# Packing two images' patch rows on 128 partitions in a ViT tower kernel: row tiles, quadrants, and one slot for the class rows

## The chip, the cores and the metric

The kernel runs on 1 core of one Trainium2 chip. The time is device microseconds (us) of an execution. An execution that was profiled also has a trace with a span, from the first to the last instruction that the profiler saw.

## The reference, cut to what matters

32 images of 3x128x128 are cut into 64 patches of 16x16 each and embedded in 64 features; a class token goes in front, so an image has L = 65 rows. Four blocks follow, each added to its input h and each fed with a layer norm of h:

```python
h = tok(x)                                  # patches @ Wp + position, class token in front
h = h + attention(layernorm(h))             # 8 heads, row i sees only rows j < i, row 0 gets none
# feed-forward: 8 experts for every row, mixed with weights that depend on the row's place l:
w = softmax(mean_over_images(u) @ Wr + br)  # (65, 8)
h = h + sum_e w[l,e] * (relu(bn(relu(bn(u@W1[e]))@W2[e])) @ Wo[e] + bo[e])
# state-space convolution over the 65 rows of an image, one kernel K of 65 taps a feature:
h = h + (causal_conv(K, u) + D * u)
# routing: each row goes to its best of 8 experts, 325 slots each, in order of row number;
e = argmax(softmax(u @ gate_w)); pos = rank of the row among the rows of its expert
h = h + (pos < 325) * prob * (relu(u @ w1[e] + b1[e]) @ w2[e] + b2[e])
```

The first row of an image, the class row, takes part in all blocks.

## The kernel before, in words

One Bass program; every engine has its own list of instructions and waits on semaphores, so the order in each engine's section of `build` is the order of the work. Products run on TensorE (PE), elementwise work on VectorE (DVE), copies out of PSUM and activations on ScalarE (ACT), the rest on GpSimd (POOL); SyncE (SP) issues most transfers.

**Layout.** `hh` (the stream) and `uu` (its norm) hold 65 partitions, one a row of the image (64 patches, then the class row), by 32 images by 64 features. Work goes by four groups of eight images (`G`, `GB`). `ut` is `uu` turned: features on partitions, written twice (partitions 0 to 63 and 64 to 127).

**Layer norm** (16 times: four blocks, four groups): eight statistics instructions (`bn_stats`, L666), two sums (L668, L669: `mean`), four small steps (L675 to L678: `var`) on DVE; `centre` (hh minus mean, L352) and `root` (a power, L359) on POOL; `scale` (L695) on DVE. `turn_norm` (L1143) turns the eight images on PE and `turned` copies them out on ACT.

**Start.** Four products that only keep PE busy (`keep_warm`, L1113), the position table, then for group 0 `embed` (L1126), `turn_tokens`, `tokens`, the norm, `keys` (L1154: two row tiles of 64 by 512) and the first `scores` (L1237: four quadrants of 64x64 by 256).

**Attention**: a loop over 16 pairs of images p; PE, ACT, DVE and POOL hand a pair to each other (`scores`, `rowmax`, `expo_`, `rowsum`, `norm` L366 on POOL, `turn_probs` L1249, `ptcopy`, `attend` L1260, `attended`), and the next groups' embedding and norms lie in between. In the same loop the convolution's kernel K is made: `roots`, `turn_roots`, and 24 small steps `at_roots` (L848 to L885) on DVE after the pairs.

**Feed-forward**: the 2080 columns of `ut` in five chunks of 6 or 7 images (`BCH`), two experts at a time: 20 steps of `layer1` (L1272, weights 65 by 128), `relu1` (L524, ACT), `layer2` (L1283, two experts' 64x64 on the diagonal of a 128x128 block), `relu2` (L534), `weigh` (L948, DVE: by the mixing weights `wb`), `layer3` (L1294), `mixed`, `turn_mixed` (L1306), `fed` (L957). The mixing weights come from `feature` (sums of `ut` over images), a product, a softmax and another product; POOL then adds the mixed output bias to hh (L411).

**Convolution**: K goes to DRAM as shifted windows and comes back as `toep`, 65 by 64 by 65 (L299 to L303). 64 products of 64x32 (L1414), eight adds into hh (L999). The class row's own product with K is done by DVE on one partition (L993, L994).

**Routing**: the fourth norm, `turn_last` (L1428), `gate` (L1435), then for each half of the images `choice` (L1035 to L1052) and `places` on DVE with running counts from PE (`queue`). ACT copies rows into `up`, the table that is scattered: 128 partitions by 16 pairs by 130; the class rows get there by transfers (`uc`). POOL scatters the table in 16 indirect transfers and one for the class rows (L441, L446), SP gathers the slots, PE, ACT and DVE run the eight experts, and POOL scatters 24 tiles to the output (L455).

## Time and profile before

| | us |
|---|---|
| median of 3 runs | 284.98 (283.48 to 291.26) |
| the profiled execution | 283.17 |
| its span | 281.4 |
| PE busy | 188.8 (67%) |
| DVE busy | 196.9 (70%) |
| POOL busy | 129.4 (46%) |
| ACT busy | 102.1 (36%) |

Busy times are sums of the durations of an engine's instructions; no engine is busy throughout, so the table alone does not say what bounds the kernel: each stage has to be read for itself. The profiled execution took 1.8 us more than its span, and lies 1.8 us below the median. PEclk is the clock that TensorE was granted, as a share of 2.4 GHz: 0.50 is 1.2 GHz.

### The profile page before, as it was taken

To read this page: it belongs to the slowest core of one execution; us is meant where nothing else is said; L and a number is where in the kernel's file an instruction comes from. 1 tells how busy PE (TensorE), PEld (TensorE's weight loads), DVE (VectorE), ACT (ScalarE), POOL (GpSimd) and SP (SyncE) were. 2 spreads that over 40 slices of the span, in tenths; PEclk is the share of its full clock that TensorE was granted. 3 is DMA by queue.
4 is the path that set the end of the run, shared out by engine and by line. 5 is a ranking of instruction groups with operands and counts; after the bars stand their busy time and mean duration, and the time that the engine had idled before them with its cause. 6 is when DMAs were issued, how large, how long until landed. Compare 5 with 4: busy or idle time off the path is not lost.

```text
span 281.4 us, 4551 instructions
## 1 busy us (share of the span) xinstructions
PE 188.8 (67%) x1621; PEld 115.7 (41%) x1621; DVE 196.9 (70%) x566; ACT 102.1 (36%) x201; POOL 129.4 (46%) x124
## 2 busy tenths in 40 slices
PE   5594779598789776699989997812751007998700
PEld 3352224344344544365434546712651005766600
DVE  4858726959999999989594679899868100499820
ACT  2332545316556434359656656013241000332000
POOL 4213403464374945513191118507805772067773
PEclk9777879869979999779999999855555557999555
DMA  7995000000000020000019493004000113300000
GB/s 262 411 382 207 0 0 2 0 2 0 3 0 3 3 96 2 2 0 1 0 26 127 70 185 99 2 0 78 0 4 28 53 40 107 103 5 13 22 16 16
DMA packets 16091, 16.69 MB, mean 59 GB/s; under 512 B 12038, under 2 KB 14729, under 8 KB 15491
## 3 DMA queue, kind: packets, MB, share of 16 engines
q1 hardware_dynamic: 14405, 14.69, 19.8%
q0 software_dynamic: 1376, 1.43, 1.8%
q8 instruction: 13, 0.21, 0.3%
q10 hardware_dynamic: 288, 0.27, 0.3%
q14 instruction: 9, 0.07, 0.1%
...
## 4 chain that ended last, share of the span: by engine, by line
DVE 31%; PE 25%; issue 16%; POOL 16%; DMA 6%; ACT 3%; POOLq 1%; SPq 1%; DVEq 0%
POOL out L455 6%; DVE bst L666 5%; PE ps L1126 4%; POOL expert_slots L441 4%; DMA rx<-in_x 3%; PE ps L1272 3%; POOL lrs L359 3%; PE ps L1154 3%; DVE lsqd L676 3%; DVE rv L948 3%; POOL rx L366 2%; PE ps L1283 2%; DVE rs L744 2%; PE ps L1294 2%; DVE uu L695 2%
## 5 line engine op out<-in xcount | busy, mean ns | idle before, releaser
L352 POOL TENSOR_TENSOR uu<-hh,lmean 65x512 f32<-65x512 f32 x14 | 14.7, 1053 | 52.6 <-DVE lmean L669 41.5
L366 POOL TENSOR_TENSOR rx<-rxt,rc 128x512 f32<-128x512 f32 x16 | 18.0, 1129 | 36.1 <-DVE rc L827 36.1
L455 POOL DMA_INDIRECT out<-rv x24 | 23.1, 961 | 19.9 <-DVE rv L1095 14.1
L359 POOL TENSOR_TENSOR lrs<-lvs,expo 65x8 f32<-65x8 f32 (+1 forms) x15 | 28.6, 1910 | 7.1 <-DVE lvs L678 7.1
L1113 PE MATMUL ps<-c_sb 128*128 128x256 f32 x44 | 13.5, 473 | 19.4 <-DMA expert_slots<-rx,ixs 15.9
L441 POOL DMA_INDIRECT expert_slots<-rx,ixs x16 | 15.9, 991 | 13.9 <-DVE ixs L1073 9.3
L1102 DVE TENSOR_SCALAR rz<-ps 128x336 f32<-128x336 f32 x8 | 4.0, 500 | 22.9 <-PE ps L1472 22.9
L1272 PE MATMUL ps<-utf,rs 128*128 128x390 f32 (+1 forms) x40 | 19.8, 580 | 0.0
L1113 PEld LDWEIGHTS ps<-c_sb 128*128 128x128 f32 x44 | 10.4, 243 | 21.4 <-issue 16.1
L1249 PE MATMUL ps<-c_sb,rx 128*128 128x128 f32 x64 | 11.3, 304 | 11.3 <-POOL rx L366 11.3
L524 ACT ACTIVATE rv<-ps,bna 128x390 f32<-128x390 f32 (+1 forms) x20 | 13.9, 697 | 12.3 <-PE ps L1272 12.0
L666 DVE BATCH_NORM_STATS2 bst<-hh 65x6 f32<-65x64 f32 x128 | 17.6, 206 | 0.4
L948 DVE TENSOR_TENSOR rv<-rv,wb 128x390 f32<-128x390 f32 (+1 forms) x20 | 15.2, 809 | 3.3 <-PE ps L1294 3.1
L1283 PE MATMUL ps<-rv,rs 128*128 128x390 f32 (+1 forms) x40 | 17.3, 514 | 0.1
L643 ACT COPY rz<-ps 64x336 f32<-64x336 f32 x8 | 3.5, 432 | 34.2 <-PE ps L1464 34.1
L514 ACT COPY rxt<-ps 128x512 f32<-128x512 f32 x16 | 9.4, 587 | 15.7 <-PE ps L1249 15.6
L816 DVE TENSOR_REDUCE mx<-ps 128x8 f32<-128x512 f32 x16 | 10.8, 674 | 5.8 <-PE ps L1237 5.6
L534 ACT ACTIVATE rv<-ps,bna 128x390 f32<-128x390 f32 (+1 forms) x20 | 14.0, 698 | 2.0 <-DVE rv L948 1.3
L1249 PEld LDWEIGHTS ps<-c_sb,rx 128*128 128x128 f32 x64 | 7.3, 150 | 17.6 <-POOL rx L366 14.4
L1260 PE MATMUL ps<-rv,rxt 128*64 128x64 f32 x256 | 12.3, 245 | 3.3 <-ACT rxt L514 3.0
L1260 PEld LDWEIGHTS ps<-rv,rxt 128*64 128x64 f32 x256 | 10.0, 153 | 10.4 <-ACT rxt L514 9.0
L1154 PE MATMUL ps<-utf,mm_ 64*128 64x512 f32 x32 | 11.5, 816 | 3.7 <-ACT utf L478 3.6
...
## 6 DMA issues: line engine op xcount, KB each, us to landing
...
kernel_windows<-kx SPq DMA_DIRECT2D x1, 1024.0 KB, 11.7
rxt<-kernel_windows SPq DMA_DIRECT2D x1, 1024.0 KB
...
```

What stands on the lines that cost most here:

```text
L359: po.tensor_tensor(lrs[:, v, 0], lvs[:, v, 0], expo[0:L, 0:GB * n], ALU.pow).then_inc(ln_pow, 1)
L366: po.tensor_tensor(pp[p % 2].rearrange("p (h j) -> p h j", h=NH), sx[p % 3].rearrange("p (h j) -> p h j", h=NH), rc[:, p % 3].unsqueeze(2) ...
L441: po.indirect_dma_start(out=slots, out_offset=bass.IndirectOffsetOnAxis(ap=ixs[:, c:c + 1], axis=0), in_=up[:, c, :], in_offset=None, boun ...
L455: po.indirect_dma_start(out=tokens_out, out_offset=bass.IndirectOffsetOnAxis(ap=row, axis=0), in_=xb[0:SP, k, D:2 * D], in_offset=None, bo ...
L666: m = ve.bn_stats(bst[:, i, b, :], hh[:, GB * g + b, :])
L948: ve.tensor_tensor(h2w[k % 4][:, 0:nb * L].rearrange("p (b l) -> p b l", b=nb), h2[k % 8][:, 0:nb * L].rearrange("p (b l) -> p b l", b=nb) ...
L1113: pe.matmul(bank(b, 256), ident, c128[:, 0:256], start=True, stop=True)
L1154: m = pe.matmul(bank(key_bank(g, k) + q), mm_[D * q:D * q + D, k].rearrange("p r f -> p (r f)"), grp(utk, g)[D * q:D * q + D, :, 0:D], sta ...
L1249: m = pe.transpose(bank(6, 128, 128, 128 * j), pp[p % 2][:, 128 * j:128 * j + 128], ident)
L1260: m = pe.matmul(ps[D * a:D * a + D, 7, D * (p % 4):D * (p % 4) + D], pt[p % 2][:, 128 * j + D * a:128 * j + D * a + D], vv[:, 2 * p + a, j ...
L1272: pe.matmul(bank(k % 2, nb * L), w1r[:, 2 * a:2 * a + 2, :].rearrange("p e h -> p (e h)"), ut[:, b0:b0 + nb].rearrange("p b l -> p (b l)") ...
L1283: pe.matmul(bank(2 + k % 2, n), w2f[:, k % EP, :], h1[k % 2][:, 0:n], start=True, stop=True).then_inc(l2_done, 1)
```

## The change

**Layout.** `hh` and `uu` become 128 partitions by 17 slots by 64: slots 1 to 16 hold a pair of images each, patches of one in partitions 0 to 63, of the other in 64 to 127; slot 0 holds the class rows. A group of eight images is four slots (five for group 0). A norm so has four or five statistics instructions, and its elementwise steps 256 or 320 columns on 128 partitions where there were 512 on 65. Copies of class columns: the class token is the same for all images until the convolution, so `ut` gets one column for it, broadcast.

**Feed-forward.** Patches alone: `utf` is 64 features by 2048 columns. Eight units (a group of 512 columns by four experts): `layer1` is two row tiles of 64 rows, `layer2` four quadrants of 64x64, `layer3` two column tiles as before. The class row is one column and goes its own way (`first_row`, in three parts between the units).

**Convolution.** Only a 64x64 window a feature, loaded twice (both halves of the partitions); 128 products of 64x64 weights by 16 columns in two quadrants. The class row's part of the patches' result is one table `tconv`, added by POOL; four adds write the sum straight into `up`, from which the fourth norm reads and into which it writes.

**Routing** works on 9 and 8 slots, 72 and 64 columns on 128 partitions, instead of 128 columns on 65; the class rows' places get a product and six steps of their own (`first_places`).

**Moved.** `at_roots` goes from DVE to POOL, into the attention loop after pairs 13, 15 and 16. The sum over images for the mixing weights goes from DVE to PE (16 accumulating products). For the blocks 3 and 4 subtraction and scaling are one DVE instruction a slot and `centre` goes from POOL. PE gets 4 + 1 + 9 more `keep_warm` products ahead of `embed(0)`, 4 ahead of the first `turn_norm`, and 10 where there were 12 ahead of the convolution.

```diff
-KW = D + L + 1
-BCH = [(0, 7), (7, 7), (14, 6), (20, 6), (26, 6)]
+KW = D + L
+UNITS = 2 * G
+HB = PAIRS // 2
...
-        hh = sb("hh", [L, B, D])
-        uu = sb("uu", [L, B, D])
+        hh = sb("hh", [128, NS, D])
+        uu = sb("uu", [128, NS, D])
...
+            sp.dma_start(kd.rearrange("m h l -> h m l"), windows).then_inc(kd_out, 16)
+            sp.wait_ge(kd_out, 16)
+            sp.wait_ge(pv_done, PAIRS)
+            for a in range(2):
+                sp.dma_start(toep[D * a:D * a + D, :, :], kd).then_inc(t_in, 16)
...
+                if p in ROOTS:
+                    at_roots(ROOTS.index(p))
...
+                else:
+                    for j in range(s.start, s.stop):
+                        o = NS * kind + j
+                        m = ve.tensor_scalar(normed(kind)[:, j, :], stream(kind)[:, j, :], lmean[:, o, :], lrs[:, o, :],
+                                             ALU.subtract, ALU.mult)
+                    m.then_inc(ln_u, 1)
...
-            keep_warm(4, 4)
+            keep_warm(4, 8)
             pe.wait_ge(tok_in, 16)
...
+            keep_warm(4, 9)
             pe.wait_ge(wp_in, 16)
             embed(0)
...
+                for r in range(2):
+                    pe.matmul(bank(r), w1q[D * r:D * r + D, s, :], utf[D * r:D * r + D, 512 * g:512 * g + 512],
+                              start=True, stop=True).then_inc(l1_done, 1)
...
+                for r in range(2):
+                    for a in range(2):
+                        c = a ^ r
+                        m = pe.matmul(ps[D * c:D * c + D, 2 + r, :], w2q[D * a:D * a + D, 2 * (k % 2) + r, :],
+                                      h1[k % 2][r][D * a:D * a + D, :], start=True, stop=True)
+                    m.then_inc(l2_done, 1)
...
+                for h in range(16 * q, 16 * q + 16):
                     for a in range(2):
-                        h = 16 * q + 8 * a + j
-                        m = pe.matmul(ps[D * a:D * a + D, q, B * j:B * j + B], toep[:, h, 0:NPOS], uu[:, :, h],
-                                      start=True, stop=True)
+                        m = pe.matmul(bank((2, 3, 5, 7)[q], PAIRS, 128, PAIRS * (h % 16))[D * a:D * a + D],
+                                      toep[D * a:D * a + D, h, :], uu[D * a:D * a + D, 1:NS, h], start=True, stop=True)
```

The order on three engines. First POOL at the end of attention. Before (L366 is `norm`, L374 the bias, L352 and L359 `centre` and `root`, L411 the output bias):

```order
L366 TENSOR_TENSOR rx<-rxt,rc 128x512 x3
L374 TENSOR_TENSOR hh<-hh,bub 65x512
L366 TENSOR_TENSOR rx<-rxt,rc 128x512 x3
L352 TENSOR_TENSOR uu<-hh,lmean 65x512
L359 TENSOR_TENSOR lrs<-lvs,expo 65x8
L352 TENSOR_TENSOR uu<-hh,lmean 65x512
L359 TENSOR_TENSOR lrs<-lvs,expo 65x8
L411 TENSOR_TENSOR hh<-hh,bow 65x512 x4
```

The same place in the change (L388 `norm`, L397 the bias, L405 and L421 `at_roots`, L374 `centre`, L381 `root`):

```order
L388 TENSOR_TENSOR rx<-rxt,rc 128x512 x3
L397 TENSOR_TENSOR hh<-hh,bub 128x256
L388 TENSOR_TENSOR rx<-rxt,rc 128x512
L405 TENSOR_TENSOR rs<-rs 65x64 x8
L421 TENSOR_TENSOR rs<-rs 65x64
L374 TENSOR_TENSOR uu<-hh,lmean 128x256
L381 TENSOR_TENSOR lrs<-lvs,expo 128x4
L388 TENSOR_TENSOR rx<-rxt,rc 128x512 x2
L405 TENSOR_TENSOR rs<-rs 65x64 x10
```

Nine steps of `at_roots`, a `centre` and a `root` now stand between the probabilities of pair 13 and those of pair 14; the rest of `at_roots` follows pair 15.

PE in the feed-forward, two of 20 steps and a turn before (L1272, L1283, L1294 the three layers, L1306 the turn):

```order
L1272 MATMUL ps<-utf,rs 128x390
L1283 MATMUL ps<-rv,rs 128x390
L1294 MATMUL ps<-rv,rs 64x455 x2
L1272 MATMUL ps<-utf,rs 128x390
L1283 MATMUL ps<-rv,rs 128x390
L1306 MATMUL ps<-c_sb,rv 65x64 x7
```

Two of eight units and the end in the change (L1301, L1314, L1327, L1339 the same four; L1460 and L1464 the class row's products):

```order
L1301 MATMUL ps<-utb,rs 128x512 x2
L1314 MATMUL ps<-rv,rs 64x512 x4
L1327 MATMUL ps<-rv,rs 64x512 x2
L1314 MATMUL ps<-rv,rs 64x512 x4
L1327 MATMUL ps<-rv,rs 64x512 x2
L1460 MATMUL ps<-c_sb,uu 64x1
L1339 MATMUL ps<-c_sb,rv 128x64 x4
L1327 MATMUL ps<-rv,rs 64x512 x4
L1464 MATMUL ps<-c_sb,kfirst 128x64 x2
L1339 MATMUL ps<-c_sb,rv 128x64 x4
```

A unit is two, four and two products of 512 columns; the second layer of the last unit has the turn of group 1 and the class row's products behind it.

DVE around the convolution before (L993, L994 the class row; L999 the adds; L666 statistics):

```order
L695 TENSOR_TENSOR uu<-uu,lrs 65x512
L682 TENSOR_TENSOR uu<-hh,lmean 65x512
L695 TENSOR_TENSOR uu<-uu,lrs 65x512
L993 TENSOR_TENSOR rv<-uu,rxt 1x2048
L994 TENSOR_TENSOR hh<-hh,rv 1x2048
L999 TENSOR_TENSOR hh<-hh,ps 64x32x8 x8
L666 BN_STATS bst<-hh 65x6 x8
```

And in the change (L733 scaling, L1000 to L1004 the class row's tables, L1011 the adds, L705 statistics):

```order
L1000 COPY tconv<-ps 128x64
L1001 COPY kzero<-ps 128x64
L1003 TENSOR_TENSOR kzero<-kzero,uu 128x64
L1004 TENSOR_TENSOR rx<-hh,kzero 128x64
L733 TENSOR_SCALAR uu<-hh,lmean,lrs 128x64 x4
L1011 TENSOR_TENSOR rx<-hh,ps 128x16x16 x4
L705 BN_STATS bst<-rx 128x6 x5
```

The two instructions on one partition are gone, four adds stand for eight, and they write the routing table (`rx` is its buffer).

## Rows read from the trace of the kernel before

**Rows 1.** Windows by stage: start:end and length in us, busy us (instructions), clock, DMA.
```profile
0.00:31.80 31.80, 19.03 (x129) 10.88 (x130) 20.40 (x72) 9.75 (x15) 11.50 (x19) 0.79 0.73 279
31.80:111.80 80.00, 62.81 (x784) 33.80 (x784) 66.18 (x151) 36.63 (x66) 38.06 (x37) 0.91 0.03 10
111.80:139.40 27.60, 24.38 (x144) 13.87 (x142) 22.85 (x75) 17.11 (x31) 8.31 (x7) 0.88 0.00 1
139.40:178.70 39.30, 35.05 (x177) 18.23 (x175) 29.33 (x85) 21.70 (x44) 19.67 (x15) 1.00 0.59 91
...
212.90:281.40 68.50, 30.38 (x166) 23.07 (x166) 29.24 (x92) 7.51 (x19) 39.82 (x41) 0.67 0.15 41
```

**Rows 2.** Timeline of the start: start us, length us, engine, line, operation, count.
```profile
3.50 3.65 PE L1113 MATMUL ps<-c_sb 128*128 128x256 f32 x8 [3.50 <-DMA c_sb<-in_c]
...
11.09 5.39 PE L1126 MATMUL ps<-rx,wp 128*64 128x256 f32 x24 [3.05 <-DMA rx<-in_x]
...
18.23 2.81 PE L1126 MATMUL ps<-rx,wp 128*64 128x256 f32 x24
...
26.76 3.79 PE L1154 MATMUL ps<-utf,mm_ 64*128 64x512 f32 x8 [1.49 <-ACT utf L478]
```

**Rows 3.** Timeline, PE: products in four quadrants and in two row tiles.
```profile
64.68 0.66 PE L1237 MATMUL ps<-rz,utf 64*64 64x256 f32 x8
...
67.20 1.13 PE L1154 MATMUL ps<-utf,mm_ 64*128 64x512 f32 x4 [0.85 <-ACT utf L478]
```

**Rows 4.** Groups by form: busy us, mean ns of one, idle before.
```profile
L359 POOL TENSOR_TENSOR lrs<-lvs,expo 65x8 f32<-65x8 f32 x14 | 25.5, 1820 | 6.6 <-DVE lvs L678 6.6
...
L695 DVE TENSOR_TENSOR uu<-uu,lrs 65x512 f32<-65x512 f32 x10 | 7.0, 695 | 1.8 <-POOL lrs L359 1.7
...
L403 POOL TENSOR_TENSOR bna<-s_sb,expo 128x4 f32<-128x4 f32 x2 | 2.0, 1006 | 0.0
...
L380 POOL TENSOR_TENSOR rz<-rz 128x252 f32<-128x252 f32 x1 | 0.6, 612 | 0.0
```

**Rows 5.** Timeline, POOL: the probabilities of pairs 14 and 15.
```profile
115.95 2.04 POOL L366 TENSOR_TENSOR rx<-rxt,rc 128x512 f32<-128x512 f32 x2 [3.15 <-DVE rc L827]
```

**Rows 6.** Timeline: the first weighing beside POOL's bias, and one alone.
```profile
139.42 6.11 POOL L411 TENSOR_TENSOR hh<-hh,bow 65x512 f32<-65x512 f32 x4 [9.07 <-DVE bow L938]
...
139.45 4.96 DVE L948 TENSOR_TENSOR rv<-rv,wb 128x455 f32<-128x455 f32 x3
...
151.82 1.04 DVE L948 TENSOR_TENSOR rv<-rv,wb 128x390 f32<-128x390 f32 x2 [1.77 <-PE ps L1294]
```

**Rows 7.** Groups by form: ACT's first activation, in two widths.
```profile
L524 ACT ACTIVATE rv<-ps,bna 128x390 f32<-128x390 f32 x12 | 8.1, 676 | 9.5 <-PE ps L1272 9.5
...
L524 ACT ACTIVATE rv<-ps,bna 128x455 f32<-128x455 f32 x8 | 5.8, 730 | 2.8 <-PE ps L1272 2.5
```

**Rows 8.** Timeline of the convolution: class row, products, adds.
```profile
178.69 3.96 DVE L993 TENSOR_TENSOR rv<-uu,rxt 1x2048 f32<-1x2048 f32 x1
...
178.71 5.20 PE L1414 MATMUL ps<-uu,rxt 65*64 65x32 f32 x128 [1.38 <-DVE uu L695]
...
184.99 3.56 DVE L999 TENSOR_TENSOR hh<-hh,ps 64x256 f32<-64x256 f32 x8
```

**Rows 9.** Windows of one us inside the convolution.
```profile
179.00:180.00 1.00, 1.00 (x42) 1.00 (x40) 1.00 (x1) 0.00 (x0) 0.89 (x1) 1.00 0.00 0
182.00:183.00 1.00, 1.00 (x24) 1.00 (x23) 0.96 (x2) 0.00 (x0) 0.00 (x0) 0.50 0.00 0
```

**Rows 10.** Timeline, DVE: one norm's first and last step, the first choice.
```profile
191.64 1.10 DVE L666 BATCH_NORM_STATS2 bst<-hh 65x6 f32<-65x64 f32 x8
...
193.65 0.17 DVE L678 TENSOR_SCALAR lvs<-lsqd 65x8 f32<-65x8 f32 x1
...
202.28 0.29 DVE L1035 TENSOR_REDUCE rs<-ps 65x16 f32<-65x128 f32 x1
```

**Rows 11.** DMA issues: KB each, median us from issue to landing.
```profile
kernel_windows<-kx SPq DMA_DIRECT2D x1, 1024.0 KB, 11.7
```

More of the change, by code:

```diff
@@ L434, in _ @@
+            po.wait_ge(tc_cp, 2)
+            po.wait_ge(ln_u, 3 * G)
+            h = hh[:, 1:NS, :]
+            po.tensor_tensor(h, h, tconv[:, :].unsqueeze(1).broadcast_to([128, PAIRS, D]), ALU.add).then_inc(tc_add, 1)
+            for g in range(G):
+                root(3, g)
             po.wait_ge(z_out, 16 * NE * SC // ZR)
@@ new lines, in _ @@
+            turned(1, 2)
+            relu1(2)
+            relu2(1)
+            relu1(3)
+            relu2(2)
+            turned(1, 3)
+            sc.wait_ge(rt_max, 1)
+            sc.activation(rt[:, 8:16], bank(5, NE, L, D), ACT.Exp, bias=rt[:, 0:1],
+                          accum_out=rt[:, 1:2]).then_inc(rt_exp, 1)
+            relu1(4)
+            relu2(3)
+            for k in range(5, UNITS + 4):
+                if k < UNITS:
+                    relu1(k)
+                if k <= UNITS:
+                    relu2(k - 1)
+                if k % 2 and k <= UNITS + 3:
+                    mixed((k - 5) // 2)
@@ L964, in _ @@
+            for k in range(UNITS + 4):
+                if k < UNITS:
                     weigh(k)
-                if k == 2:
-                    ve.memset(toep[0:D, :, D:L], 0.0).then_inc(t_zero, 1)
+                if k == 1:
                     ve.wait_ge(kx_done, 1)
@@ L1396, in _ @@
                         pe.wait_ge(ut_cp, 2 * (G + i))
-                    turn_norm(G + i)
+                    turn_norm(1, i)
             pe.wait_ge(sub_ok, PAIRS)
             pe.wait_ge(pt_cp, PAIRS)
-            for k in range(2, STEP3[-1] + 2):
-                experts(k)
-            pe.wait_ge(r2_ok, EP * len(BCH))
-            keep_warm(2, 12)
+            turn_norm(1, 2)
+            layer1(2)
+            layer2(1)
+            first_row(1)
+            layer1(3)
+            layer2(2)
@@ new lines, in _ @@
+            first_row(2)
+            turn_norm(1, 3)
+            for j in range(PAIRS):
+                m = pe.matmul(bank(5, D, D), uu[:, 1 + j, :], ident2, start=(j == 0), stop=(j == PAIRS - 1))
+            m.then_inc(ft_done, 1)
+            pe.wait_ge(ft_ok, 2)
+            pe.matmul(bank(5, NE, L, D), feat[:, :], wra[:, :], start=True, stop=True).then_inc(lg_done, 1)
+            layer1(4)
+            pe.wait_ge(w_ok, 1)
+            pe.transpose(bank(5, L, NE, 128), rt[:, 16:24], ident[0:L, 0:L]).then_inc(wtt_done, 1)
```

1055 lines of the change are left out of this document (538 added, 517 removed).

## The prediction, made before the result was known

> **What bounds the kernel now.** I read the windows by stage first. They show that no engine bounds the whole: from the start to 31.8 us loads and a 1.2 GHz TensorE (granted clock 0.79 in the mean), in attention DVE (66.18 us busy of 80) and PE (62.81) together, then 27.6 us of hand-overs, then PE (35.05 of 39.3 in the feed-forward), and after 212.9 us POOL, 39.82 of 68.5 [rows 1]. So each stage gets a sum of its own. The timelines and the groups by form then give the price of one instruction of each kind, among them the two tilings that the change uses throughout and this kernel already uses once each [rows 3]. A trace's "x" counts two passes for each float product. The sum is made against the profiled execution (283.17 us, span 281.4); the median of the runs is 1.8 us higher.
>
> **Start (31.8 us): gain 1.4, bounds -3 and +3.** `keep_warm`: four products of 256 columns took 3.65 us, 0.91 each, at 1.2 GHz [rows 2]. 18 of them (4+4, 1, 9) now stand before `embed(0)`. That group before ran 5.39 us from 11.09, at 1.2 GHz for most of it, the next one 2.81 us at 2.4 [rows 2]. If the clock rises after the first eight or nine of them, the rest take 0.46 and `embed(0)` starts near 15.1, takes 2.81 and ends at 17.9, against 16.5 (11.09 + 5.39): 1.4 late. If it does not rise, it starts near 20.7 and ends at 26. What follows gains: one token add for two, five statistics for eight (0.137 each by 1.10 for eight [rows 10], 0.4), half the columns in `scale` (0.695 for 512 [rows 4]), a power over 5 columns for 8, and `keys` at 2.4 GHz, twice 1.13 [rows 3] for 3.79 [rows 2]. That is some 2.8 in all.
>
> **Attention to 111.8 (80 us): gain 5, bounds 2 and 7.** Pairs are as before. Five norm blocks save four statistics (0.55) and half of `scale` (0.35): 4.5 us of DVE, of which its busy share (0.83) counts, 3.7. The power falls from 1.82 to 1.01 us [rows 4], and the adds and copies in these blocks have half the columns; I take 1.3 for both.
>
> **Pair 13 to the first weighing (27.6 us): loss 1.3, bounds -5 and +3.** POOL did the probabilities of pair 14 at 115.95 [rows 5]. Now nine `at_roots` steps, a `centre` and a `root` stand before them. No row has a 65x64 step on POOL; a 128x252 one took 0.61 [rows 4], an upper bound; I take 0.4, so 3.6, and 0.6 and 1.0 for the other two, plus one instruction of probabilities, 1.04: 6.2 against 4.15, which is 2 late, and DVE, PE and ACT behind these probabilities wait for it. Then DVE no longer does `at_roots` and the sums over images; PE pays for the sums (16 products) and for `first_row`, and the weighing table on DVE now comes ahead of the first weighing. I take 0.7 as the net gain. If a small step costs the least that a row shows (0.17 on DVE [rows 10]) POOL is even; if 0.61, it is 4 late.
>
> **Feed-forward (39.3 us to 28.7): gain 10.6, bounds 3 and 15.** A unit needs on PE two row tiles of 512, 1.13 [rows 3]; four quadrants of 512: at 256 these took 0.66 together [rows 3], and one product of 256 alone takes 0.46 at 2.4 GHz (half of 0.91), so 0.92 + 0.2 = 1.1; two column tiles 1.1; with the turns 3.5. ACT: 676 ns at 390 columns and 730 at 455 [rows 7] give 0.83 ns a column, 777 ns at 512; four are 3.1. So PE and ACT are nearly in balance, at 3.5 us a unit; eight units are 28 us, of which layer 1 of four and layer 2 of three stand before the first weighing. The first weighing runs beside POOL's bias, where three took 4.96 us instead of 1.56 (three at 0.52) [rows 6]: 2.0 for it. Then seven pairs of activations and a copy, 11.5, up to the second layer of unit 7. The tail is a chain: layers and turn 2.6, the rest on DVE in its order: add and mean/variance of group 1, 2.0; weighing 1.4; scaling and the class row's tables 1.1; PE 0.9; add and moments of group 2, 2.0; scaling 0.6; group 3, 2.0, power 1.1, scaling 0.6. That is 14.3; with 0.9 of waits the stage is 28.7. The eight statistics (1.10) become four (0.55) and six small steps remain, 1.04 in sum (191.64 + 1.10 to 193.65 + 0.17 less idle time) [rows 10]. 39.3 before had 35.05 of PE [rows 1], and 3 is what remains if the waits of the tail double.
>
> A group of quadrants costs 0.2 us more than one product alone, and a unit changes its tiling three times; that is 0.6 in my 3.5. The Trainium skill (TensorEngine Tiling (Array Packing), Key Properties) speaks against such a stage: it says that a change of the tiling mode, not merely of the tile, drains TensorE. The row agrees in sign. Without any price for it PE's unit would be 2.9, ACT's 3.1 would set the pace, and the sum would end near 254.
>
> **Convolution (9.9 us to 8): gain 1.9, bounds -2 and +5.** DVE's class row went ahead of the adds, 178.69 to 184.99 [rows 8]; it is gone. PE had 128 products in 5.20 us [rows 8]: 42 products and 40 loads in a microsecond at 2.4 GHz, 24 and 23 at 1.2 [rows 9]. Now 256 (two passes of 128) with 16 columns: in turn 6.1 us at 2.4 GHz, 10.7 at 1.2, 4.4 if the two row groups overlap by half and a little. Since the clock halved within this stage before, I take 7.5, and 0.45 for the last add (3.56 / 8 [rows 8]).
> The Trainium skill (TensorE: Matmul & The Clock Gate, LDWEIGHTS) lets a load take its columns divided by 1.2, in nanoseconds, whatever the rows. For 64 columns that is 53, and the stage would take 14 us by it (an estimate). The rows have 25, and they decide.
>
> **Routing to the first scatter (24.3 us to 15.8): gain 8.5, bounds 5 and 10.** A norm of four slots is 1.6 us of DVE (0.55 + 1.04) and 0.6 of scaling, with no `centre` on POOL between. The last of four blocks reaches the first choice 8.6 us after the adds, where it was 13.6 (188.6 to 202.28 [rows 10]). From there 10.7 us to the first scatter become 7.2: 72 and 64 columns instead of 128 and no row copies on ACT.
>
> **Scatter and experts (68.5 us): 0, bounds -1 and +1.** POOL's transfers and the experts stay [rows 1].
>
> Sum: 1.4 + 5 - 1.3 + 10.6 + 1.9 + 8.5 = 26.1. The span becomes 255.3, and with the 1.8 around it the time **257 us**. If the stages' bounds are independent, their half widths add in squares to about 8.
>
> **Rivals.**
> *TensorE at 1.2 GHz in the feed-forward.* The clock was 1.00 there, 0.88 and 0.91 before it [rows 1]. With PE waiting for ACT more often it could fall, as it did in the convolution [rows 9]. A unit then costs PE 6.3 instead of 3.5: over the seven units after the first weighing 20 us, 277; over half of them 267. For it: PE's busy share falls from 0.89. Against it: ACT is nearly as long, so PE's gaps are short. 0.10.
> *The windows come late.* The convolution kernel now goes to `toep` in two loads of 1 MB behind the write, which took 11.7 us before [rows 11]. `at_roots` ends near 139 by my sum, the write near 151; at the rate of the start's loads, 279 GB/s [rows 1], 2 MB take 7.5, so 159, before the convolution needs them at 163. If each load is as slow as the write and they share nothing, 175: 12 late, 269. 0.08.
> *The tiles take turns* (the change does not do what it says, and the slower side). Quadrants and row tiles on one half of the array each take as long as a whole one. Then a unit is 2 + 4 + 2 products of 0.91 at 2.4 GHz, 7.3 instead of 3.5: over seven units 24 us of the gain are gone, 281; at 1.2 GHz 14.6 a unit, over 307. It is slower than before from about 37 us of added PE time on, that is when some 40% of this serial work meets 1.2 GHz. Against it: four quadrants took 0.66 where in turn it would be 1.8 [rows 3]. 0.03.
> *Little gain*: POOL's steps and DVE's waits in the front eat most of the 10.6 and 8.5, 280 to 285. 0.04.
> *Convolution loads in turn at 1.2 GHz*: 256 at 43 ns [rows 9], 11.1 + 0.45 where I have 8, 260.6. 0.05, inside the range. By the Trainium skill's rule on loads cited above it would be 263.
> *More than forecast*: the packed norms free DVE in attention fully, and PE overlaps more, below 246. 0.05.
> The forecast has the remaining 0.65, 246 to 265.
>
> **Range and chances.** From 246 (under it 0.05) to 270: above it lie the worse half of the clock rival, the turns and the little gain, 0.12. A measurement tells 2% (5.7 us) from no change. Faster than 279.3: all but the turns, the little gain and a tenth of the clock case, 0.92; same 0.06, with a third of the turns; slower than 290.7 0.02, their rest.
>
> **What would show it.** Start: `embed(0)` at 2.4 GHz, ending near 18. The first probabilities of pair 14 about 2 us later than their new pair 13 alone would give. A unit at 3.5 us with layer 2's four quadrants near 1.1; a unit over 6 with clock 0.50 is the clock rival, and quadrants near 3.6 the turns. In the chain of waits no DMA before the convolution; a wait on the windows there is the second rival. First scatter near 187, end near 255. Wrong would I be if DVE's small steps, whose cost does not fall with the columns, hold the stages: then the moments after the convolution stay at 3 us a block, and the first scatter comes after 195.

## The result: half of the forecast gain

The change took 271.46 us (269.61 to 281.31, four runs) against 285.28 before: a ratio of 0.952, interval 0.944 to 0.960. That is faster, as forecast, but 13.6 us of span where 26.1 were forecast, and just outside the range (246 to 270). One thing has to be known for the numbers below: in some executions of most versions, and in all four of `tail_filler`, the experts' products run at 1.2 GHz to the end, and from the first to the last scatter it is then 72.5 us instead of 63.5; so edits ahead of that are judged by their own stretch of the trace, and the times given below are those of the other executions.

The profiled execution took 269.61 us (span 267.8). By stage, in us; the limits are the first scores, the probabilities of pair 13, the first weighing, the first product of the convolution, the end of its last add and the first scatter:

| stage | before | forecast | after |
|---|---|---|---|
| start | 31.8 | 30.4 | 29.0 |
| attention | 80.0 | 75.0 | 70.7 |
| pair 13 to first weighing | 27.6 | 28.9 | 29.4 |
| feed-forward | 39.3 | 28.7 | 40.15 |
| convolution | 9.9 | 8.0 | 10.7 |
| routing | 24.3 | 15.8 | 19.7 |
| scatter and experts | 68.5 | 68.5 | 68.1 |

The windows by stage of the changed kernel, with the columns of [rows 1]:

```profile
0.00:29.00 29.00, 21.72 (x162) 15.37 (x163) 18.00 (x65) 9.74 (x15) 9.73 (x19) 1.00 0.82 307
29.00:99.73 70.73, 56.72 (x767) 31.09 (x767) 60.52 (x130) 36.33 (x65) 31.30 (x36) 1.00 0.03 10
99.73:129.13 29.40, 23.36 (x209) 12.90 (x209) 14.74 (x51) 18.29 (x32) 14.54 (x31) 0.88 0.00 1
129.13:169.28 40.15, 33.79 (x148) 17.58 (x146) 27.64 (x89) 13.29 (x20) 15.15 (x14) 0.79 0.50 112
169.28:180.01 10.73, 10.26 (x257) 10.15 (x256) 1.68 (x4) 0.00 (x0) 0.56 (x1) 0.70 0.02 3
180.01:199.69 19.68, 12.03 (x54) 9.90 (x54) 14.18 (x80) 2.68 (x5) 4.20 (x5) 0.50 0.15 28
199.69:267.80 68.11, 30.38 (x183) 22.83 (x183) 28.47 (x97) 7.27 (x17) 39.70 (x41) 0.68 0.15 42
```

Against [rows 1] the clock is the sign to read: 1.00 where it was 0.79 and 0.91, but 0.79 in the feed-forward, where it was 1.00. There it was 0.50 twice, from 129.3 to 136.1 us and from 156.6 to 166.8. PE is busy in the stage for 33.79 us, nearly the 35 of before; 16.4 of them lie in these two pieces, so that at 2.4 GHz throughout it would be some 26 (an estimate: 33.79 less half of 16.4).

PE's timeline of the changed kernel from the first weighing to the convolution (L1362 class row, L1327 and L1301 layers 3 and 1, L1314 layer 2, L1339 turn, L1464 class products, L1135 filling, L1480 convolution):

```profile
129.39 1.97 PE L1362 MATMUL ps<-rs,c2w 128*128 128x64 f32 x8
...
131.90 1.98 PE L1327 MATMUL ps<-rv,rs 128*64 128x512 f32 x4
133.81 2.08 PE L1301 MATMUL ps<-utb,rs 64*128 64x512 f32 x4
...
142.07 1.13 PE L1301 MATMUL ps<-utb,rs 64*128 64x512 f32 x4
143.12 1.09 PE L1314 MATMUL ps<-rv,rs 64*64 64x512 f32 x8
144.15 1.08 PE L1327 MATMUL ps<-rv,rs 128*64 128x512 f32 x4
...
155.96 0.66 PE L1464 MATMUL ps<-c_sb,kfirst 64*128 64x64 f32 x4 [4.68 <-DVE kfirst L989]
156.54 1.97 PE L1339 MATMUL ps<-c_sb,rv 128*128 128x64 f32 x8
158.44 1.98 PE L1327 MATMUL ps<-rv,rs 128*64 128x512 f32 x4
161.10 1.97 PE L1339 MATMUL ps<-c_sb,rv 128*128 128x64 f32 x8 [0.69 <-ACT rv L607]
162.86 6.49 PE L1135 MATMUL ps<-c_sb 128*128 128x256 f32 x20
169.28 10.26 PE L1480 MATMUL ps<-uu,rxt 64*64 64x16 f32 x256
```

A unit at 142 us is 1.13 + 1.09 + 1.08, as [rows 3] promised. But the same layers take 1.98 and 2.08 at 131.90 and 133.81, and ACT waits for them:

```profile
135.98 1.45 ACT L590 ACTIVATE rv<-ps,bna 128x512 f32<-128x512 f32 x2 [3.02 <-PE ps L1301]
```

From 156.54 on a turn and layer 3 again take 1.97 and 1.98, behind a gap of 4.68 us in which PE waited for `kfirst` from DVE. On DVE, ahead of that, and on POOL beside it:

```profile
151.61 1.29 DVE L958 TENSOR_TENSOR rv<-rv,wb 128x512 f32<-128x512 f32 x2
153.20 2.32 DVE L733 TENSOR_SCALAR uu<-hh,lmean,lrs 128x64 f32<-128x64 f32 x4 [0.30 <-POOL lrs L381]
...
155.62 0.28 DVE L989 TENSOR_SCALAR kfirst<-kx,ucol 64x128 f32<-64x128 f32 x1
```
```profile
151.78 1.39 POOL L381 TENSOR_TENSOR lrs<-lvs,expo 128x4 f32<-128x4 f32 x1 [5.83 <-DVE lvs L716]
153.29 1.90 POOL L492 MEMSET utb<- 1x2176 f32 x1
```

The scaling (L733) of 0.98 us took 2.32 beside POOL's memset; the column behind it, `kfirst`, is what PE waits for, and layer 3 of unit 7 stands behind that wait in PE's order, though its input was weighed by 152.9.

### The profile page after: what moved, and what is told of

It is laid out like the page before. It is cut to its first block, busy times and chain, and to the rows that moved or that the text cites. A ratio compares the mean times of both kernels' runs of the same rounds, so it can differ in the third digit from the quotient of the medians.

```text
span 267.8 us, 4709 instructions
## 1 busy us (share of the span) xinstructions
PE 188.2 (70%) x1774; PEld 119.8 (45%) x1774; DVE 165.2 (62%) x512; ACT 87.6 (33%) x154; POOL 115.2 (43%) x143
## 4 chain that ended last, share of the span: by engine, by line
PE 41%; DVE 19%; POOL 14%; issue 13%; ACT 7%; DMA 3%; POOLq 1%; SPq 0%; DVEq 0%; ACTq 0%
PE ps L1135 7%; POOL out L521 6%; PE ps L1148 4%; PE ps L1480 4%; PE ps L1301 4%; POOL expert_slots L508 3%; PE ps L1505 3%; PE ps L1327 3%; PE ps L1314 2%; POOL rx L388 2%; DVE rs L783 2%; PE ps L1339 2%; DVE rxt L859 2%; DVE mx L855 2%; POOL lrs L381 2%
## 5 line engine op out<-in xcount | busy, mean ns | idle before, releaser
L1135 PE MATMUL ps<-c_sb 128*128 128x256 f32 x76 | 23.8, 478 | 18.9 <-DMA expert_slots<-rx,ixs 15.4
L381 POOL TENSOR_TENSOR lrs<-lvs,expo 128x4 f32<-128x4 f32 (+1 forms) x16 | 18.2, 1140 | 42.7 <-DVE lvs L716 42.7
L388 POOL TENSOR_TENSOR rx<-rxt,rc 128x512 f32<-128x512 f32 x16 | 17.2, 1080 | 35.2 <-DVE rc L866 35.2
L521 POOL DMA_INDIRECT out<-rv x24 | 23.1, 962 | 19.7 <-DVE rv L1117 13.6
L1135 PEld LDWEIGHTS ps<-c_sb 128*128 128x128 f32 x76 | 18.1, 246 | 22.2 <-issue 15.5
L508 POOL DMA_INDIRECT expert_slots<-rx,ixs x16 | 15.7, 982 | 14.5 <-DVE ixs L1087 10.3
L958 DVE TENSOR_TENSOR rv<-rv,wb 128x512 f32<-128x512 f32 x16 | 13.1, 944 | 4.8 <-PE ps L1327 3.1
L855 DVE TENSOR_REDUCE mx<-ps 128x8 f32<-128x512 f32 x16 | 10.8, 674 | 6.0 <-PE ps L1262 6.0
L783 DVE RECIPROCAL rs<-rs 128x260 f32<-128x260 f32 x8 | 13.9, 1742 | 0.0
L590 ACT ACTIVATE rv<-ps,bna 128x512 f32<-128x512 f32 x16 | 11.6, 773 | 7.0 <-PE ps L1301 7.0
L599 ACT ACTIVATE rv<-ps,bna 128x512 f32<-128x512 f32 x16 | 11.6, 777 | 5.3 <-DVE rv L958 4.4
L1548 PE MATMUL ps<-rz,rx 65*128 65x336 f32 x32 | 11.8, 470 | 1.8 <-DVE rz L1124 1.6
L1558 PEld LDWEIGHTS ps<-rxt,rz 128*112 128x112 f32 x96 | 11.7, 194 | 2.7 <-issue 1.4
L666 ACT COPY utb<-ps 64x512 f32<-64x512 f32 (+1 forms) x4 | 2.4, 605 | 31.2 <-PE ps L1497 31.2
L1558 PE MATMUL ps<-rxt,rz 128*112 128x64 f32 x96 | 11.6, 276 | 1.2 <-DVE rz L1124 1.2
## 6 DMA issues: line engine op xcount, KB each, us to landing
rx<-in_x SPq DMA_DIRECT2D x3, 1536.0 KB, 12.1
expert_slots<-rxt SPq DMA_DIRECT2D x8, 170.6 KB, 17.1
```

The costliest lines, as they stand in the source:

```text
L381: po.tensor_tensor(lrs[:, v, 0], lvs[:, v, 0], expo[:, 0:wide(g)], ALU.pow).then_inc(ln_pow, 1)
L388: po.tensor_tensor(pp[p % 2].rearrange("p (h j) -> p h j", h=NH), sx[p % 3].rearrange("p (h j) -> p h j", h=NH), rc[:, p % 3].unsqueeze(2) ...
L508: po.indirect_dma_start(out=slots, out_offset=bass.IndirectOffsetOnAxis(ap=ixs[:, c:c + 1], axis=0), in_=up[:, c + 1, :], in_offset=None, ...
L521: po.indirect_dma_start(out=tokens_out, out_offset=bass.IndirectOffsetOnAxis(ap=row, axis=0), in_=xb[0:SP, k, D:2 * D], in_offset=None, bo ...
L783: ve.reciprocal(g_inv[:, v], g_inv[:, v]).then_inc(g_recip, 1)
L855: ve.tensor_reduce(mx4, raw, X, ALU.max).then_inc(mx_ok, 1)
```

## The experiments

The stretches of the changed kernel's versions, each from its one trace, in us (from first scores to pair 13; pair 13 to first weighing; first weighing to layer 2 of unit 7; first weighing to convolution; convolution to last add; last add to first scatter):

| kernel | attention | front | to unit 7 | feed-forward | convolution | routing |
|---|---|---|---|---|---|---|
| changed kernel | 70.7 | 29.4 | 17.1 | 40.15 | 10.7 | 19.7 |
| tail_filler | 70.8 | 29.4 | 17.1 | 37.1 | 11.0 | 19.7 |
| class_late | 72.5 | 29.2 | 17.2 | 35.3 | 12.6 | 19.7 |
| roots_late | 72.4 | 28.4 | 17.2 | 40.6 | 10.8 | 19.7 |
| ports | 72.4 | 29.1 | 19.0 | 49.3 | 10.2 | 19.7 |
| ports_one | 71.6 | 29.4 | 17.7 | 41.1 | 11.5 | 19.7 |
| conv_route_fill | 70.7 | 29.4 | 17.1 | 40.15 | 13.3 | 17.7 |
| experts_warm | 73.1 | 28.4 | 17.1 | 40.2 | 10.6 | 19.7 |
| start_cold | 73.3 | 28.5 | 17.2 | 40.5 | 10.8 | 19.7 |
| stats_thrice | 74.7 | 29.4 | 17.1 | 40.1 | 10.8 | 19.9 |
| front_fill | 71.7 | 29.5 | 14.8 | 37.4 | 11.5 | 19.7 |
| no_conv_warm | 72.5 | 29.2 | 17.2 | 38.7 | 14.3 | 19.7 |
| combined | 72.4 | 28.4 | 17.8 | 35.0 | 11.8 | 19.7 |
| combined_warm | 71.7 | 27.7 | 19.1 | 37.5 | 10.2 | 19.7 |
| best | 71.9 | 27.1 | 15.7 | 32.9 | 11.9 | 19.7 |

**The tail of the feed-forward: clock or order.** `tail_filler`:

```diff
+                    pe.wait_ge(r2_ok, 2 * UNITS)
+                    keep_warm(3, 9)
                     pe.wait_ge(uc_cp, 1)
```

> The changed kernel with nine more products of 256 columns on PE where it waits for the class row's table at the end of the feed-forward (4.7 us idle, after which the granted clock was 0.50). Theory 'clock': the clock stays at 1.00 through the last turns and layer 3, the last turn takes 1.1 us instead of 1.97, layer 3 of unit 7 1.1 instead of 1.98, and the convolution starts near 165.9 instead of 169.3; time 3 to 4 us below the changed kernel's. Rival 'order': the tail is a chain of waits and DVE's steps, in which the clock hardly counts: less than 1 us.

PE's timeline of this kernel:

```profile
151.37 4.15 PE L1135 MATMUL ps<-c_sb 128*128 128x256 f32 x18
...
156.72 1.10 PE L1339 MATMUL ps<-c_sb,rv 128*128 128x64 f32 x8
157.75 1.08 PE L1327 MATMUL ps<-rv,rs 128*64 128x512 f32 x4
159.52 1.10 PE L1339 MATMUL ps<-c_sb,rv 128*128 128x64 f32 x8 [0.69 <-ACT rv L607]
...
166.38 10.52 PE L1482 MATMUL ps<-uu,rxt 64*64 64x16 f32 x256 [1.38 <-DVE uu L733]
```

The gap is filled, the clock stays up, the turns are back to 1.10, and the stretch is 3.1 us shorter: the clock theory, as expected.

`class_late` moves the block of the class products (L1464) behind `turn_mixed(G - 1)`:

> The changed kernel with the class row's two products on PE placed behind the last turn, where they stood ahead of the turn of group 2 and of layer 3 of unit 7. Theory 'order': these two no longer wait for the column that DVE makes behind its scaling (155.6 us); layer 3 of unit 7 runs near 153 instead of 158.4, the convolution starts near 164.4 instead of 169.3, and the time falls by 4 to 5 us. Theory 'clock' adds that PE's gap is then under 2 us and the clock stays at 1.00 there. Rival: something else on DVE is late (the scaling beside POOL's memset) and takes the wait's place; under 1.5 us.

```profile
155.73 1.08 PE L1327 MATMUL ps<-rv,rs 128*64 128x512 f32 x4 [0.66 <-DVE rv L958]
157.49 1.10 PE L1339 MATMUL ps<-c_sb,rv 128*128 128x64 f32 x8 [0.69 <-ACT rv L607]
...
159.31 4.58 PE L1135 MATMUL ps<-c_sb 128*128 128x256 f32 x20
167.09 12.15 PE L1479 MATMUL ps<-uu,rxt 64*64 64x16 f32 x256 [3.19 <-DVE uu L733]
```

Layer 3 of unit 7 waits 0.66 us, for the weighing; the stretch is 4.9 us shorter, just as expected, with the clock at 1.00 from 138.4 us to the convolution. But the fillers (L1135) now end at 163.9, PE is idle for 3.2 us, and the convolution takes 12.6 us instead of 10.7: 1.9 given back. The time, 266.2 and 270.0 us, fell by less than the expected 4 to 5.

**POOL beside DVE.** `ports` drops L478's four adds, adds the bias in the turn and moves both memsets behind `tc_add`:

```diff
-                    m = pe.matmul(bank(6 + g % 2, D, 128, D * j), y3[g % 2][:, 128 * j:128 * j + 128], ident2,
-                                  start=True, stop=True)
+                    pe.matmul(bank(6 + g % 2, D, 128, D * j), y3[g % 2][:, 128 * j:128 * j + 128], ident2,
+                              start=True, stop=False)
+                    m = pe.matmul(bank(6 + g % 2, D, 128, D * j), wtd[:, 0, :], bof[:, :], start=False, stop=True)
```

> The changed kernel without POOL's four adds of the mixed output bias beside the first weighings (the bias is added by PE, one short product a slot behind the turn, into the same sums) and with POOL's two memsets moved behind the add of the class row's table. Theory 'contention': the first four weighings, which took 4.62 us beside POOL, take 2.6; the scaling of group 1, which took 2.32 us beside the memset, takes 0.98; the convolution comes 3 to 4 us earlier than with the changed kernel. Rival: the activations and the half clock set the pace there and the wait for the class column stays behind DVE's weighings: under 1.5 us.

The contention went (the first four weighings took 2.49 us, the scaling 0.98) and the stretch grew by 9 us (279.7 to 280.7 us in all), since my own edit cost more than it saved. Part of PE's first turn:

```profile
143.41 0.43 PE L1331 MATMUL ps<-c_sb,rv 128*128 128x64 f32 x2
143.77 0.43 PE L1333 MATMUL ps<-bof,wtd 8*128 8x64 f32 x2
144.13 0.43 PE L1331 MATMUL ps<-c_sb,rv 128*128 128x64 f32 x2
```

Each short product over 8 partitions costs 0.36 us from start to start, and so does each of the turn's now, where four took 1.10: a turn is 2.9 us, at 1.2 GHz 4.9. `ports_one` puts one bias product of 256 columns ahead of the four:

> As the kernel in which PE adds the mixed output bias and POOL's memsets come late, but with the bias of a group as one product of 256 columns ahead of the four of the turn, where each of the four had a short one behind it and a turn took 2.9 us instead of 1.1. Theory 'alternation': a product over 8 partitions between products over 128 costs far more than its columns, so with one change a turn takes 1.5 to 1.7 us, and from the first weighing to the convolution it is 36.5 to 38.5 us, where the changed kernel has 40.15 and the one with four short products 49.3. Rival: the extra products themselves cost; a turn takes 2 us or more and the stretch over 42.

The turn takes 1.7 us (0.69 and 1.10, overlapping), where alternating made it 2.9. The Trainium skill (TensorEngine Tiling (Array Packing), Key Properties) says that a change of tiling mode drains TensorE; if a product over 8 partitions is such a change, these rows agree. The stretch, 41.1 us, is far from the 36.5 to 38.5 of the theory and near the rival's 42: without POOL, and with one bias product of 0.69 us, the first half is not shorter (17.7). POOL's 2.1 us lay beside something longer. The time was 271.5 to 274.6 us.

**What that is.** PE runs at 1.2 GHz from 129 to 136. `front_fill` fills PE's small waits ahead of it and moves the wait for DVE's last add of attention (`o_add`) forward:

```diff
             first_row(1)
+            pe.wait_ge(o_add, G)
+            keep_warm(7, 1)
...
+            keep_warm(7, 1)
             pe.wait_ge(ft_ok, 2)
...
+            keep_warm(7, 2)
             pe.wait_ge(wtt_cp, 3)
-            pe.wait_ge(o_add, G)
```

> The changed kernel with four filling products of 256 columns on PE between 117 and 127 us, where it waits for ACT and for the mixing weights, some 2 us of idle time in all, after which the granted clock was 0.50 from 129 to 136 us. Theory 'clock': the clock stays at 1.00, the class row's eight products take 1.1 us instead of 1.97, layer 3 of unit 0 and layer 1 of unit 5 1.1 each instead of 2, ACT's 3 us of idle time behind them go, and from the first weighing to the second layer of unit 7 it is 13.5 to 15 us instead of 17.1; first weighing to convolution 36.5 to 38.5 instead of 40.15. Rival 'contention': POOL's bias beside the weighings sets this half; it stays within 1 us.

```profile
131.28 1.10 PE L1362 MATMUL ps<-rs,c2w 128*128 128x64 f32 x8
...
133.45 1.08 PE L1327 MATMUL ps<-rv,rs 128*64 128x512 f32 x4 [0.71 <-DVE rv L958]
134.46 1.13 PE L1301 MATMUL ps<-utb,rs 64*128 64x512 f32 x4
135.52 1.09 PE L1314 MATMUL ps<-rv,rs 64*64 64x512 f32 x8
```

The class row's products take 1.10, layer 3 of unit 0 1.08, layer 1 of unit 5 1.13; 14.8 us to unit 7 instead of 17.1. POOL's bias is still beside the weighings, so the clock, not the contention, set the first half. The time was 267.7 to 271.1 us.

**Do the terms add?** `combined` is `class_late`, `ports_one` and `roots_late` (below):

> The changed kernel with the four edits together: class row's products behind the last turn, bias as one product a group on PE, memsets late, at_roots on POOL behind pairs 15 to 17. If the three delays (the wait for the class column, POOL beside the weighings and the scaling, the nine steps ahead of pair 14) are separate terms of the 11.5 us that the feed-forward took over the forecast, they add: from the first weighing to the convolution 32 to 34.5 us instead of 40.15 and the time 7 to 9 us below the changed kernel's, 261.5 to 264.5. Rival: each uncovers the next wait on the same chain; the stretch stays above 36 and the gain under 5 us.

35.0 us, between the two expectations and 0.3 better than `class_late` alone; 266.2 to 268.5 us, ratio 0.942 (0.923 to 0.960), a gain of some 3 us over the changed kernel, as the rival has it. The delays overlap. `combined_warm` has `keep_warm(4, 16)` for 10:

> The four edits together, with 16 filling products instead of ten ahead of the convolution. Where the class row's products came late PE stood idle for 3.2 us ahead of the convolution, which then fell to 1.2 GHz at once and took 12.15 us instead of 10.26. With six more products PE has work until the convolution: it starts at 2.4 GHz, takes 10 to 10.5 us, and the time is 1.5 to 2.5 us below the combined kernel's. Rival: the clock falls during the products, they then take 0.91 each, end late and the convolution starts 3 us or more later.

The convolution is 1.6 us shorter, as expected, but starts 2.5 later: 1.3 for a first half with more of 1.2 GHz (127.3 to 137.5 us), 1.2 after it. The time was 265.2 and 266.9 us. `best` adds to `combined` the fillers of `front_fill`, `first_row(3)` behind layer 3 of unit 1 and the class tables behind the last scaling:

> The combined kernel (class products late, bias as one product a group, memsets late, at_roots late) with the four filling products of the run before, the class row's third layer behind layer 3 of unit 1, and its tables on DVE behind the last scaling. If clock and order are the two terms that the forecast missed, the stretch from the first weighing to the convolution is 30 to 32.5 us, near the 28.7 of the forecast, and the time 2.5 to 4 us below the combined kernel's 267.7. Rival: DVE's chain of weighings, adds and moments sets it whatever PE does; the stretch stays above 34.

Two windows of this kernel, of the units and of the tail, and its first product of the convolution:

```profile
128.00:144.00 16.00, 14.12 (x80) 5.25 (x76) 10.40 (x29) 10.26 (x16) 1.50 (x4) 1.00 0.52 113
144.00:161.00 17.00, 15.18 (x80) 9.41 (x80) 12.71 (x57) 3.10 (x6) 3.40 (x3) 1.00 0.70 158
```
```profile
161.35 11.42 PE L1476 MATMUL ps<-uu,rxt 64*64 64x16 f32 x256 [1.33 <-DVE uu L727]
```

The clock is 1.00 throughout, and the stretch 32.9: between the two expectations. It took 263.57 us (262.8 to 264.7), ratio 0.932 (0.927 to 0.938), the lowest times of all versions. Of the 4.2 us over the forecast's 28.7, 2.2 lie ahead of unit 7's layer 2 and 2.0 behind it (17.2, summed as 15.2), where the last wait is PE's for DVE's scaling (L727).

**The front.** `roots_late` sets `ROOTS = (15, 16, 17)` and moves DVE's reciprocal to `p == 17`:

> The changed kernel with the three parts of at_roots on POOL moved behind pairs 15, 16 and 17 (and DVE's reciprocal with them). Theory: without the nine steps ahead of them the probabilities of pair 14 come 1.6 us earlier, PE's gap of 3.4 us shrinks to 1.8, the clock stays at 1.00 from 105 to 112 us, and the first weighing comes 2 to 4 us earlier than 129.1; the time falls by the same 2 to 4 us. Rival: the chain of the mixing weights or ACT's activations sets the first weighing anyway: under 1 us.

The probabilities of pair 14 came 4.6 us after those of pair 13 instead of 5.95: the nine steps cost 1.3 up to there. The clock fell all the same, and the front took 28.4 us, 0.7 less than in `class_late`, `ports` and `no_conv_warm`, which had the same clock in attention (0.95): under 1 us, the rival. Without any edit there the front took 28.4 (`experts_warm`) to 29.4, so even that is not clear of the spread; nor can the time (270.0 to 272.7) show it.

**The convolution and routing.** `conv_route_fill`:

```diff
+                    if h % 16 == 7:
+                        keep_warm(4, 1)
                 m.then_inc(cv_done, 1)
+                keep_warm(4, 1)
+            keep_warm(4, 9)
```

> The changed kernel with eight products of 256 columns between the convolution's products (one after every 16) and nine behind them, ahead of the last turns. Theory 'clock falls in the convolution because its products are short': the clock stays at 1.00 up to the gates, the convolution takes some 10 us as now (6.5 + 3.7), and the first choice comes 8 to 9 us after the last add instead of 12.5, so the first scatter comes 3 to 4 us earlier. Rival 'the clock falls there whatever fills the gaps': the fillers run at 0.91 each and cost, and the first scatter comes 4 to 9 us later.

Windows of the changed kernel inside the convolution, and of this one:

```profile
170.00:172.00 2.00, 2.00 (x76) 2.00 (x72) 0.42 (x1) 0.00 (x0) 0.00 (x0) 1.00 0.04 8
174.00:176.00 2.00, 2.00 (x42) 2.00 (x40) 0.00 (x0) 0.00 (x0) 0.00 (x0) 0.50 0.04 8
```
```profile
170.00:178.00 8.00, 8.00 (x166) 6.21 (x164) 0.84 (x2) 0.00 (x0) 0.00 (x0) 1.00 0.02 4
178.00:186.00 8.00, 8.00 (x110) 6.80 (x108) 3.95 (x24) 0.00 (x0) 1.18 (x1) 1.00 0.24 45
```

A window counts each product that reaches into it, those across its edges too, so 76 and 42 in 2 us are too high as rates; by their starts the products follow each other every 29 ns in the changed kernel before the clock falls and every 54 ns behind. With fillers between them the clock did not fall. The first gate then takes 1.28 us, not 2.31 (below):

```profile
188.70 1.28 PE L1509 MATMUL ps<-gwa,utb 65*128 65x8 f32 x10 [0.78 <-ACT utb L666]
```

The first choice comes 10.6 us after the last add, not 12.6. But the fillers cost the convolution 2.5 us, where the theory had it unchanged, so the first scatter comes no earlier and nothing is won (271.7 us). `no_conv_warm` leaves out `keep_warm(4, 10)`:

> The changed kernel without the ten filling products ahead of the convolution. The convolution then starts when the last scaling ends, some 2 us earlier. Theory 'they hold the clock': PE is idle for 4 us before, the convolution runs at 1.2 GHz throughout and takes 12.2 us or more instead of 10.3, as where it followed an idle stretch of 3.2 us; time unchanged within 1 us. Rival 'they only queue': the convolution takes 10.3 as before and the time falls by 2 us.

```profile
170.49 13.84 PE L1479 MATMUL ps<-uu,rxt 64*64 64x16 f32 x256 [4.38 <-issue]
```

The convolution came 1.5 us earlier, ran at a clock of 0.50 throughout and took 14.3 us, 3.6 more; 273.7 to 274.6 us. By the two stretches the ten fillers are worth 2.1 us.

**Start, attention and experts.** `before_warm` adds `keep_warm` of 4, 1, 9 and 4 to the kernel before; `start_cold` takes them out of the changed one:

> The kernel before with only the 18 more products that keep PE busy: four, one and nine ahead of the first embedding, four ahead of the first turn. Theory 'warm start': the clock, which was 0.79 in the start and 0.91 in attention, becomes 1.00 in both as in the changed kernel, and the time falls by 5 to 8 us, so that about half of the 13.6 us of gain is not due to the packing. Rival 'packing': the start gains 1 to 2 us, attention nothing, and the time falls by under 2.5 us.

> The changed kernel with the start's filling products as before: four, not 18, ahead of the first embedding and none ahead of the first turn. Theory 'packing': the first scores come 1 to 2 us later than the 29.3 us of the changed kernel, and attention from there to the probabilities of pair 13 takes at most 2 us more than its 70.4; time 1 to 3 us above. Rival 'warm start': the clock falls in attention as in the kernel before (0.91) and attention takes 4 to 9 us more.

Neither moves the time: 1.002 (0.997 to 1.008), and 268.1 to 271.3 us. The 18 products cost the changed kernel 0.9 us or more (first scores at 28.1 without them, 28.9 to 30.5 in the versions with them), and pair 13's probabilities came at 112.6 us in `before_warm`, no earlier than the 111.8 of the kernel before. So the warm start is not what shortened attention. But `before_warm` does not show what the clock is worth there: it rose to 0.94 in the start and stayed at 0.90 in attention, not the 1.00 of the theory. In `start_cold` it was 0.96, and attention took 73.3 us, 2.6 more than in the changed kernel: between the two expectations. `stats_thrice` asks whether DVE is why:

```diff
-                for j in range(s.start, s.stop):
-                    m = ve.bn_stats(bst[:, kind, j, :], stream(kind)[:, j, :])
+                for to in (2, 3, kind) if kind < 2 else (kind,):
+                    for j in range(s.start, s.stop):
+                        m = ve.bn_stats(bst[:, to, j, :], stream(kind)[:, j, :])
```

> The changed kernel with every statistics instruction of the first two norms issued three times (two into unused places): 8 or 10 more a block, 1.2 us more of DVE in each of the blocks that lie in attention, some 7 us in all between the first scores and the probabilities of pair 13. Theory 'DVE paces attention': that stretch, 70.4 to 73.3 us in the changed kernel and its variants, grows by 5 to 8 us, as it shrank by 9.5 when DVE lost 5.6 us of work. Rival 'PE's clock and POOL pace it': it grows by under 2.5 us.

The 34 statistics added ahead of pair 13's probabilities are 4.3 us (6.7 for 51 against 2.4 for 17); the stretch took 74.7 us at a clock of 0.98, where the four versions with that clock took 71.6 to 71.9. That is 3 us more, between the two expectations: some two thirds of the added time are on the path. The time was 274.2 to 274.8. `experts_warm` replaces the six fillers ahead of the experts by `keep_warm(0, 34)` without the wait:

> The changed kernel with 34 products that keep PE busy ahead of the first gathered slots, from the last place on, instead of six that wait for the last but second scatter. Theory: the clock is at 1.00 when the slots come and stays there, so the experts take what they take in the changed kernel's best runs or 1 us less, in every run: time 268.5 to 270.5. Rival 'the gaps for the gathered slots lower the clock anyway': the experts' products run at 1.2 GHz in some runs, 276 or more.

The rival: two executions of four took 272.3 and 272.4 us, the two others 281.0 and 281.5 at a lower mean clock (0.79 and 0.80 against 0.83 and 0.85). What sets that is open.

## Why the forecast missed

The feed-forward, the convolution, the routing and the front together came out 18.6 us worse than forecast (11.5, 2.7, 3.9 and 0.5); the start and attention came out 5.7 better, which was luck as far as the clock made it, since the sum had no term for that in attention. Without the 5.7 the time would have been some 275.

**Feed-forward: the step that failed.** "PE and ACT are nearly in balance, at 3.5 us a unit", at a clock of 1.00, and a tail of "14.3; with 0.9 of waits". The unit was right where the clock was (3.1 us from start to start, 4.1 with a turn, which comes every second time; four quadrants 1.09). The first half took 17.1 us for 13.5: PE ran at 1.2 GHz through the class row's products, layer 3 and layer 1 while ACT stood idle for 3.0 us, and `front_fill` gave 2.3 of that back; the other 1.3 were not separated. The tail took 23.1 us for 15.2: 4.9 of the 7.9 lie in the order (`class_late`), since layer 3 of unit 7 stood behind a wait for a column that DVE makes behind its scaling. Most of what that wait cost came through the clock, which fell behind it: with the gap filled and the wait kept, 3.1 came back (`tail_filler`). The other 3.0 were not separated; 2.0 of them are still there in `best`, where the clock is 1.00 throughout. I had "scaling and the class row's tables 1.1" in the tail as DVE's work, without PE's wait for it, and took the half clock behind PE's gap for a rival of 0.10. That rival was right in kind; I had priced it over whole units, and it came in two places, behind PE's small waits and behind the gap. The bias beside the weighings, which I had priced at 2.0 (two weighings took 2.3), did not set the first half: without it that took 17.7 us (`ports_one`). What it counts at a clock of 1.00 no run separates.

**Convolution.** Forecast 8.0 with "7.5" for the products; 10.26. Here the price of a product failed, not the clock. I had read the counts of [rows 9] as rates, 42 and 24 products a microsecond, but a window counts what crosses its edges too: at these rates the kernel before would have passed some 165 products in its 2.3 us at 1.00 and 2.9 us at 0.50, and there were 128. By their starts it was 29 ns a product at 1.00 and 54 to 56 at 0.50, before and after (a float product is two passes, counted here as two, as in the prediction). With the clock at 1.00 for the first 4.35 us and then at 0.50, my 24 and 42 ns give the 7.5 of the forecast, 29 and 56 the 10.26 measured; `no_conv_warm` has 256 in 13.84 us, 54 ns each, where the rival "at 1.2 GHz" had 11.1 for all. The same counts gave the 25 ns a load. By the Trainium skill's rule cited in the prediction (TensorE: Matmul & The Clock Gate, LDWEIGHTS) a load of 64 columns would take 53 ns (an estimate). Each product here has a load of its own, so the loads too follow each other every 54 ns at 0.50, as by the rule, and every 29 at 1.00; since they go to two quadrants in turn, how long one load takes by itself these rows do not show.

**Routing.** 19.7 for 15.8. From the first choice to the first scatter it was 7.1 us, forecast 7.2. The choice came 12.6 us after the adds, not 8.6: I had counted DVE alone. In the changed kernel PE and ACT stand between the norm and the choice at 1.2 GHz:

```profile
184.77 1.25 PE L1497 MATMUL ps<-c_sb,rx 128*64 128x128 f32 x5 [5.23 <-DVE rx L733]
186.79 2.31 PE L1505 MATMUL ps<-gwa,utb 65*128 65x8 f32 x10 [0.78 <-ACT utb L666]
...
190.66 1.88 PE L1505 MATMUL ps<-gwa,utb 65*128 65x8 f32 x8 [0.67 <-ACT utb L666]
```

`conv_route_fill` shows 2.0 us of the 4.0 as clock; the rest is put down to the chain of two turns, copies and gates itself, which was missing from the sum, but no run shows that apart. The first scatter came at 199.7 us, later than the 195 that I had named as a sign of being wrong, though not for the reason named: the moments after the convolution took 1.7 us a block (180.11 to 181.82), not 3.

**Attention.** Gain 9.3 in the profiled execution (6.7 to 9.3 over the versions), forecast 5 with bounds 2 and 7. The sum priced DVE's work and had no term for PE's clock, 0.91 before and 1.00 after. Among the versions that have the same code up to pair 13 the stretch goes with the clock of its trace: 70.7 to 70.8 us at 1.00 (three versions), 71.6 to 71.9 at 0.98 (four), 72.4 to 72.5 at 0.95 (five, `class_late` below), 73.1 at 0.94:

```profile
30.18:102.65 72.47, 59.88 (x767) 32.04 (x767) 59.40 (x130) 36.31 (x65) 31.32 (x35) 0.95 0.03 10
```

At 1.75 us for 0.05 of clock, the 0.09 between before and after would be some 3 us (an estimate). DVE lost 5.7 us of work there (66.18 to 60.52), of which two thirds, as in `stats_thrice`, would be 3.8 (an estimate). The remaining 2.5 were not separated, and no run moves the clock there by itself.

**Front and start.** Loss 1.8, forecast 1.3. POOL's timeline at the place of [rows 5]:

```profile
99.73 1.04 POOL L388 TENSOR_TENSOR rx<-rxt,rc 128x512 f32<-128x512 f32 x1 [2.39 <-DVE rc L866]
100.73 3.03 POOL L405 TENSOR_TENSOR rs<-rs 65x64 f32<-65x64 f32 x8
103.84 0.31 POOL L421 TENSOR_TENSOR rs<-rs 65x64 f32<-65x64 f32 x1
104.11 0.61 POOL L374 TENSOR_TENSOR uu<-hh,lmean 128x256 f32<-128x256 f32 x1
104.69 1.01 POOL L381 TENSOR_TENSOR lrs<-lvs,expo 128x4 f32<-128x4 f32 x1
105.68 2.04 POOL L388 TENSOR_TENSOR rx<-rxt,rc 128x512 f32<-128x512 f32 x2
```

Pair 14's probabilities start 5.95 us after pair 13's, forecast 6.2; the nine steps (L405, L421) took 3.3, forecast 3.6, and `roots_late` gives 1.3 as their price up to pair 14 and no clear one beyond. The start gained 2.8, forecast 1.4 (the first scores came at 28.9 to 30.5 us in the versions with the same start); `embed(0)` ran at 2.4 GHz and ended at 16.3 us, since the clock rose during the first eight fillers (8 products in 5.15 us).

**Rivals.** The windows' loads were issued at 144.9 and 145.5 us and took at most 12.1, so they were there by 157.6, 11.7 before the convolution; that rival was no cause. The tiles did not take turns: four quadrants of 512 columns took 1.09 us. The stages' half widths add in squares to 9.3, not to the 8 of the prediction; that changes nothing in the miss.
